# One stage for projection, routing and powers, and fp32 merged maxima rounded by ScalarE in the wide attention

## The diff under test

In the wide attention the merge writes fp32 (`both`); ScalarE rounds it to bf16 (`round_maxima`); VectorE turns it after the maximum of the next unit (`turn`). `residual_projection` and `grouped_routing_stage` become one stage, `project_and_route_stage`: the logits come first on TensorE, the parameters of the powers are loaded ahead of `o`, and VectorE interleaves sums, routing and powers.

```diff
+    TURN_AT = {u + 1: c for u, c in MAX_AT.items()}
+        both = st.sb("both", [P, NC, heads, TPC])
@@ scalar
+            def round_maxima(i, c):
+                act.wait_ge(merged, NC * i + c + 1)
+                nc.scalar.activation(nmax[:, c, 0:heads * TPC].rearrange("p (h t) -> p h t", h=heads), both[:, c, :, :], ACT.Copy
+                                     ).then_inc(rounded, 1)
@@ scalar, body
+                    if TURN_AT.get(u) == 1:
+                        round_maxima(i, 1)
+                    elif TURN_AT.get(u) == 0 and not final:
+                        round_maxima(i + 1, 0)
                     exp(i, u + 1, first)
@@ vector
-                V.tensor_tensor(nmax[:, c, 0:heads * TPC].rearrange("p (h t) -> p h t", h=heads), half_max[:, 0, :, tiles],
-                                half_max[:, 1, :, tiles], ALU.min).then_inc(merged, 1)
-                dve.wait_ge(merged, NC * i + c + 1)
+                if any_before:
+                    dve.wait_ge(rounded, NC * (i - 1) + c + 1)
+                V.tensor_tensor(both[:, c, :, :], half_max[:, 0, :, tiles], half_max[:, 1, :, tiles], ALU.min).then_inc(merged, 1)
+
+            def turn(i, c, any_before):
+                dve.wait_ge(rounded, NC * i + c + 1)
                 if any_before:
                     dve.wait_ge(shift_out, DMA * BLOCKS * (NC * (i - 1) + c + 1))
                 V.transpose(nmaxT[:, c, :], nmax[:, c, :]).then_inc(max_ready, 1)
@@ vector, after the maximum of unit u
+                    if TURN_AT.get(u) == 1:
+                        turn(i, 1, not first)
+                    elif TURN_AT.get(u) == 0 and not final:
+                        turn(i + 1, 0, True)
...
-def residual_projection(nc, name, o_d, w, bias, s, beside):
-def grouped_routing_stage(nc, ident, xnT, w, bias, cT_d):
+def project_and_route_stage(nc, ident, o_d, w, bias, s, xnT, router, router_bias, cT_d, beside):
@@ sync
+            sp.dma_start(wr[:], router).then_inc(router_in, DMA)
+            sp.dma_start(router_b[:], broadcast_rows(router_bias)).then_inc(router_in, DMA)
             sp.dma_start(wt[:], w.rearrange("(k p) d -> p k d", p=P)).then_inc(consts, DMA)
             sp.dma_start(bias_b[:], broadcast_rows(bias)).then_inc(consts, DMA)
+            job.load(sp)
             for i in range(NCH):
                 if i >= 2:
                     sp.wait_ge(projected, i - 1)
                 sp.dma_start(o[:, i % 2, :, :], ...).then_inc(o_loaded[i % 2], DMA)
-                if i == 0:
-                    job.load(sp)
+            sp.wait_ge(b_copied, NT // 8)
+            sp.dma_start(cT_d[:, :], cT[:]).then_inc(stored, DMA)
             job.store(sp)
@@ tensor: transpose of the router's weights, 32 tiles of logits, then the 8 projections as before, then the 32 transposes of `parts`
@@ vector
             job.begin(dve, nc)
-            dve.wait_ge(consts, 2 * DMA)
             for k in range(3):
                 job.double(k)
-            for i in range(NCH):
-                take(i)
-                if i + 3 < job.LOG:
-                    job.double(i + 3)
-                elif i + 3 == job.LOG:
-                    job.weigh()
+            dve.wait_ge(consts, 2 * DMA)
+            group_scores()
+            compare_groups()
+            take(0)
+            rank_groups()
+            take(1)
+            find_best()
+            take(2)
+            mark_best()
+            take(3)
+            weights()
+            take(4)
+            split_weights()
+            take(5)
+            for k in range(3, 5):
+                job.double(k)
+            take(6)
+            job.double(5)
+            take(7)
+            for n in range(NT // 8):
+                dve.wait_ge(b_turned, n + 1)
+                V.tensor_copy(cT[:, n * 8 * P:(n + 1) * 8 * P]..., trb[:, n % 2, :, :]).then_inc(b_copied, 1)
+                if n < 2:
+                    job.double(6 + n)
+            for k in range(8, job.LOG):
+                job.double(k)
+            job.weigh()
```

More of the change, by code:

```diff
@@ L203, in wide_attention_stage @@
         small = st.ps("small", [P, CH])
-        names = ("w_loaded", "w_stored", "all_hi", "all_lo", "consts", "made", "hi_ready", "lo_ready", "v_ready", "peeked", "maxed", "merged",
+        names = ("w_loaded", "w_stored", "all_hi", "all_lo", "consts", "made", "hi_ready", "lo_ready", "v_ready", "peeked", "maxed", "merged", "rounded",
                  "max_ready", "scored", "exped", "added", "weighed", "read_out", "summed", "sums_read", "inverted", "normed")
-        (w_loaded, w_stored, all_hi, all_lo, consts, made, hi_ready, lo_ready, v_ready, peeked, maxed, merged,
+        (w_loaded, w_stored, all_hi, all_lo, consts, made, hi_ready, lo_ready, v_ready, peeked, maxed, merged, rounded,
          max_ready, scored, exped, added, weighed, read_out, summed, sums_read, inverted, normed) = (st.sem(n) for n in names)
@@ L527, in _ @@
             act.wait_ge(all_lo, 3 + BATCH)
+            act.wait_ge(consts, 4)
+            round_maxima(0, 0)
             exp(0, 0, True)
@@ L569, in then @@
                 def then(u):
-                    c = MAX_AT.get(u)
-                    if c == 1:
+                    if MAX_AT.get(u) == 1:
                         merge(i, 1, not first)
-                    elif c == 0 and not final:
+                    elif MAX_AT.get(u) == 0 and not final:
                         merge(i + 1, 0, True)
+                    if TURN_AT.get(u) == 1:
+                        turn(i, 1, not first)
+                    elif TURN_AT.get(u) == 0 and not final:
+                        turn(i + 1, 0, True)
                 for s in range(STEPS):
@@ L599, in _ @@
                     merge(0, 0, False)
+                elif m == PER_HALF:
+                    turn(0, 0, False)
             iterations(dve, body)
@@ L976, in _ @@
             iterations(dve, body)
-def residual_projection(nc, name, o_d, w, bias, s, beside):
+def project_and_route_stage(nc, ident, o_d, w, bias, s, xnT, router, router_bias, cT_d, beside):
     KH = o_d.shape[0] // P
-    with Stage(nc, name) as st:
+    E = 32
+    PARTS = 3
+    with Stage(nc, "out0") as st:
         o = st.sb("o", [P, 2, KH, CH])
@@ L985, in residual_projection @@
         y = st.sb("y", [P, 2, TPC, D])
+        wr, wT = st.sb("wr", [E, D]), st.sb("wT", [P, E])
+        router_b = st.sb("router_b", [P, E])
+        score, pick, tmp = (st.sb(n, [P, NT, E]) for n in ("score", "pick", "masked"))
+        comb = st.sb("comb", [P, NT, E])
+        rest = st.sb("rest", [P, NT, E])
+        parts = st.sb("parts", [P, NT, PARTS, E], BF16)
+        ident16 = st.sb("ident16", [P, P], BF16)
+        best = st.sb("best", [P, NT, 8])
+        gs = [st.sb(f"gs{n}", [P, NT * 8]) for n in range(5)]
+        pair, pair2 = st.sb("pair", [P, NT, 8, 8]), st.sb("pair2", [P, NT, 8, 8])
+        before = st.sb("before", [P, 8, 8])
+        rank = st.sb("rank", [P, NT, 8])
+        red = st.sb("red", [P, NT])
+        cT = st.sb("cT", [PARTS * E, TOK], BF16)
         acc = st.ps("acc", [P, 2, TPC, D])
+        lg = st.ps("lg", [P, NT, E])
+        turned_w = st.ps("turned_w", [P, E])
+        trb = st.ps("trb", [PARTS * E, 2, 8, P], BF16)
         job = beside(st)
@@ L989, in residual_projection @@
         o_loaded = [st.sem(f"o_loaded{n}") for n in range(2)]
+        names = ("router_in", "made", "table_stored", "w_turned", "w_ready", "logits", "route_step", "scored", "parts_ready", "b_turned", "b_copied")
+        (router_in, made, stored, w_turned, w_ready, logits, route_step, scored, parts_ready, b_turned, b_copied) = (st.sem(n) for n in names)
         block = st.block()
@@ L1000, in _ @@
                              ).then_inc(o_loaded[i % 2], DMA)
-                if i == 0:
-                    job.load(sp)
+            sp.wait_ge(b_copied, NT // 8)
+            sp.dma_start(cT_d[:, :], cT[:]).then_inc(stored, DMA)
             job.store(sp)
+            sp.wait_ge(stored, DMA)
+        @block.gpsimd
+        def _(pool):
+            nc.gpsimd.memset(before[:], 1.0).then_inc(made, 1)
+            nc.gpsimd.tensor_copy(ident16[:], ident[:]).then_inc(made, 1)
+            pool.wait_ge(made, 2)
+            nc.gpsimd.affine_select(out=before[:], in_=before[:], compare_op=ALU.is_ge, fill=0.0, base=-1,
+                                    pattern=[[1, 8], [-1, 8]], channel_multiplier=0).then_inc(made, 1)
         @block.tensor
         def _(pe):
+            pe.wait_ge(router_in, 2 * DMA)
+            nc.tensor.transpose(turned_w[:], wr[:], ident[0:E, 0:E]).then_inc(w_turned, 1)
+            pe.wait_ge(w_ready, 1)
+            for t in range(NT):
+                last = nc.tensor.matmul(lg[:, t, :], xnT[:, t * P:(t + 1) * P], wT[:], start=True, stop=True)
+            last.then_inc(logits, 1)
             pe.wait_ge(consts, 2 * DMA)
@@ L1016, in _ @@
                 last.then_inc(projected, 1)
+            pe.wait_ge(made, 3)
+            pe.wait_ge(parts_ready, 1)
+            for t in range(NT):
```

(129 more changed lines are left out.)

## What the kernel has to compute

```python
x = L0_attn_x                                   # (4, 1024, 128)
xn = _layernorm(x)
# s = L0 attention of xn
q, k, v = split_heads(x @ w_q), split_heads(x @ w_k), split_heads(x @ w_v)
attn = softmax(einsum('bnqd,bnkd->bnqk', q, k) * HEAD_DIM ** -0.5)
o = einsum('bnqk,bnkd->bnqd', attn, v)
y = o @ w_proj + b_proj + x                     # then a layer norm
# g = silu of the L0 experts of xn: sigmoid(xn @ gate_w.T), the gate bias added for the choice,
# 4 of 8 groups, 8 of 32 experts, weights scaled to a sum of 2.5
x = x + s * g
...
# block 2's attention part is a convolution with C * A**t * B, t = 0 .. 1023:
# the "powers", which depend on weights alone
A_t = jnp.power(A_c[None, :], t[:, None])
kernel = (C_c[None, :] * A_t * B_c[None, :]).T
```

## The kernel as it stood

| | us |
|---|---|
| time, median of 3 (lowest, highest) | 3628.3 (3626.35, 3632.51) |
| profiled execution: its own time; its span | 3630.93; 3629.2 |
| TensorE busy, whole span | 2859.4 (79%) |
| TensorE busy from 55 to 1355 us (wide attention) | 1226.02 of 1300, granted clock 0.99 |
| VectorE, ScalarE, GpSimd busy in the same stretch | 828.82, 668.07, 1136.85 |
| TensorE idle before `look` (L380), released by `half_max` (L540) | 44.2 in 41 waits, longest 1.4 |
| merge (L545), 64 times: shortest, median, longest | 0.168, 1.306, 2.162 |
| logits of the routing (L1381), TensorE | 13.9 |

### Its profile

The page is one execution under the profiler, slowest core; times in us unless marked ns, Lnnn a source line. Parts: engine busy times, 40 slices in busy tenths (PEclk is TensorE's granted clock), DMA queues, the critical chain, the costliest instruction groups (busy, mean ns, idle before and its releaser), DMA issues. The chain is left out here.

```text
span 3629.2 us, 66635 instructions
## 1 busy us (share of the span) xinstructions
PE 2859.4 (79%) x21131; PEld 1281.1 (35%) x21132; DVE 2360.4 (65%) x3384; ACT 1829.8 (50%) x2921; POOL 1515.0 (42%) x1109
## 2 busy tenths in 40 slices
PE   3999999999999967399954599999969911383993
PEld 1333333333333326233323122222236611162771
DVE  5666666666666625688885799999923357134662
ACT  2555555555555530144462399999944450144431
POOL 0889989989989970100000001101016603560000
PEclk9999999999999988599986699999989955696995
DMA  2011111111111115200003322222121123113002
GB/s 82 29 46 41 53 46 40 54 44 42 54 40 45 53 48 209 55 1 1 0 2 100 82 52 52 55 55 53 45 84 45 42 76 115 36 42 86 9 12 63
DMA packets 265382, 189.66 MB, mean 52 GB/s; under 512 B 149056, under 2 KB 210872, under 8 KB 264322
## 3 DMA queue, kind: packets, MB, share of 16 engines
q1 hardware_dynamic: 257154, 174.25, 16.9%
q0 software_dynamic: 8128, 14.18, 1.2%
HBM read 105.28 MB, written 67.62 MB: 48 GB/s over the span
## 5 line engine op out<-in xcount | busy, mean ns | idle before, releaser
L329 POOL TENSOR_TENSOR attn_esum<-attn_esum,attn_prob 128x1024 f32<-128x1024 f32 x384 | 903.1, 2352 | 41.3 <-ACT attn_prob L480 17.8
L540 DVE TENSOR_REDUCE attn_half_max<-attn_peek 128x2 f32<-128x1024 f32 x512 | 627.6, 1226 | 397.7 <-PE attn_peek L380 393.9
L480 ACT ACTIVATE attn_prob<-attn_score 128x1024 f32<-128x1024 f32 x512 | 512.4, 1021 | 297.3 <-PE attn_score L363 297.3
L827 ACT ACTIVATE attn_prob<-attn_score 128x512 f32<-128x512 f32 x1024 | 556.3, 596 | 72.8 <-PE attn_score L777 58.6
L844 DVE TENSOR_REDUCE attn_half_max<-attn_peek 128x2 f32<-128x1024 f32 x512 | 583.7, 1217 | 11.4 <-PE attn_peek L763 11.2
L410 PE MATMUL attn_acc<-attn_prob,attn_v 128*64 128x512 f32 x2048 | 487.9, 597 | 0.1
L793 PE MATMUL attn_acc<-attn_prob,attn_v 128*32 128x256 f32 x4096 | 328.1, 392 | 12.0 <-ACT attn_out L819 10.6
L1755 POOL DMA_INDIRECT sorted_x<-attn_sent_rows,attn_send x64 | 62.6, 978 | 555.6 <-PE attn_score L777 520.3
L763 PE MATMUL attn_peek<-attn_ke,attn_qe 48*128 48x512 bf16 x1024 | 203.0, 394 | 48.0 <-DMA attn_ke<-k 33.3
L380 PE MATMUL attn_peek<-attn_hi 64*128 64x512 f16 x1024 | 200.3, 388 | 44.2 <-DVE attn_half_max L540 44.2
L777 PE MATMUL attn_score<-attn_qe,attn_ke 49*128 49x512 bf16 x1024 | 200.8, 389 | 7.7 <-ACT attn_prob L827 5.8
(11 more groups left out here) (450 smaller groups left out, 4524.4 us busy)
## 6 DMA issues: line engine op xcount, KB each, us to landing
attn_xb<-attn_x_all SPq DMA_DIRECT2D x66, 256.0 KB, 2.5
attn_invB<-inv SPq DMA_DIRECT2D x64, 256.0 KB, 4.0
o<-attn_out SPq DMA_DIRECT2D x32, 512.0 KB, 2.7
out_o<-o SPq DMA_DIRECT2D x8, 2048.0 KB
mix_f<-picked SPq DMA_DIRECT2D x16, 512.0 KB, 7.1
experts_x<-sorted_x SPq DMA_DIRECT2D x112, 65.0 KB
attn_qe<-q SPq DMA_DIRECT2D x192, 32.0 KB
attn_ke<-k SPq DMA_DIRECT2D x192, 32.0 KB
```

What stands on the lines that cost most here:

```text
L329: nc.gpsimd.tensor_tensor(own, before, prob[:, u % NPROB, :, :], ALU.add).then_inc(added, 1)
L480: nc.scalar.activation(prob[:, u % NPROB, :, :], score[:, u % 2, :, :], ACT.Exp).then_inc(exped, 1)
L540: V.tensor_reduce(half_max[:, half, :, t], peek[:], AX.X, ALU.max, negate=True).then_inc(maxed, 1)
L827: nc.scalar.activation(prob[:, n % NPROB, :], score[:, n % RING, :], ACT.Exp).then_inc(exped, 1)
```

## Measured

Change in run time: -1.5%.

| | before | after |
|---|---|---|
| time, median of 4 (lowest, highest), us | 3629.07 (3626.35, 3632.51) | 3573.28 (3571.87, 3576.06) |
| ratio, 95% interval | | 0.9847 (0.983 to 0.9864) |
| profiled execution: its own time; its span | 3630.93; 3629.2 | 3574.13; 3572.4 |
| wide attention ends, joined (or projection) stage begins | 1354.73 | 1344.13 |
| experts' stage begins | 1518.55 | 1462.64 |

The kernel is 55.8 us faster. In the two profiled executions, whose spans differ by 56.8 us, the experts' stage begins 55.9 us earlier: 10.6 us come from the wide attention and 45.3 us from the joined stage. What lies behind differs by 0.9 us, less than repeated executions of one kernel differ among themselves.

A forecast was written before the change was run, and what follows sets the result against it. The prediction gave the joined stage and the attention each its own limit: VectorE's work plus waits, and TensorE's waits behind the merge. 3628 - 40 - 23 = 3565 us, 8 times in 10 between 3538 and 3598.

The forecast's parts named there:

- The joined stage: Projection with powers and routing joined: VectorE's two loads fill each other's waits, 124 us instead of 163.82, 40 us less.
- The sum: Joined stage, 124 us: about 11 until first parameters, 90.4 VectorE work, 8 gaps, 6 waits, 8.4 at the end.
- 8 + 6 us: Joined stage: some 8 us of gaps between chained instructions, about 6 us while the last three sums wait for TensorE.
- The last 8.4 us: End of the joined stage: from the store of the powers to the next stage, 8.4 us.
- One reading behind the forecast: Projection stage before the change: it takes 97.35 us and mostly waits for `o` to arrive.
- The merge: Wide attention: with fp32 output the merge takes 0.17 us, so about 35 us of TensorE's 44.2 us of waits return.
- The turn: Wide attention: moved a unit later, it costs 0.4 us for each of 31 items, 12 us.
- the attention's 23 us: Wide attention: net gain of 23 us, about 35 us returned less 12 us charged, called uncertain.
- The strongest way to a slower kernel: Wide attention: fp32 merges still wait, later turn costs 128 us, joined stage returns 40; about 3715 us, chance of slower 0.03.

## Review

### Why the time fell, and where the prediction was right and wrong

The main cause is the joined stage. Projection with powers and routing took 163.8 us as two stages and take 118.5 us as one; with the joined stage alone, and the attention as before, the kernel took 3586.8 us, 43.9 us less than the 3630.7 beside it. The other 10.6 us come from the place of the turn in the wide attention, not from the fp32 maxima.

**The joined stage: 40 us forecast, 45.3 measured; the mechanism held.** The forecast was that VectorE's two loads fill each other's waits, 90.4 us in all. VectorE was busy for 90.0 us. The sum had 11 us until the first parameters; they took 6.9 (1344.13 to 1351.00), because before they were issued behind the first 2 MB of `o`: VectorE began 7.5 us after the issue of the last of them began, and 2.6 us after it when they went ahead of `o`. This is most of the 5 us that were missed. Gaps and waits were 8 + 6 us in the forecast and 13 in the trace (103.1 from the first instruction of the powers to the last, less 90.0 busy); 5.1 of them were waits for projections, which were 18.8 us before. The last 8.4 us from the powers' store to the next stage became 8.5.

Against the two stages the ledger is: 5.5 us less at the head, 18.9 less for the routing's own loads and logits (1452.08 to 1471.00 before), 5.1 less for its store and barrier, and 15.8 less in VectorE's stretch (76.5 + 42.4 before, 103.1 now), 45.3 together. With VectorE in series inside the joined stage it took 138.8 us and VectorE waited 26.8 us for projections: 20 us of the 45 need the interleaving. One reading behind the forecast was loose, that the projection stage mostly waits for `o` to arrive. TensorE was busy for 63.9 of its 97.35 us; it waited for `o` for 11.5 us at the start, but later only for 3.6 us (1.74 and 1.90). VectorE waited for the parameters, 12.4 us from the stage's start, and then for TensorE's projections.

**The merge: 0.17 us forecast with an fp32 output; this step failed.** The forecast saw that the merge, which takes the minimum of the maxima's two halves (`half_max`), ends with GpSimd's running addition, and took the bf16 output for the reason. The fp32 merges have the same median, 1.304 us against 1.306, and 63 of 64 end within 0.03 us of an addition's end, as before. With the merge as a reduction that reads one view of `half_max`, fp32 output and all else equal, all 64 take 0.17 us and the kernel takes 3549.9 us. So the type did not make it wait. That the second operand in SBUF did fits every row, but the run changed the operation along with the operands, and the two were not tried apart. The trace of before held two hints. The 0.168 us that the forecast took as the price of an fp32 merge was a bf16 merge, the only one of the 64 with no addition beside it. And the remainder (`attn_lo`) wrote f16 beside GpSimd's work 124 of 128 times, with one operand from PSUM, and always took 0.65 to 0.69 us, so a 16-bit output alone did not make VectorE wait.

The Trainium skill, "SBUF — State Buffer", section "Who interferes with whom", states that a VectorE instruction with two SBUF inputs contends with a GpSimd instruction that reads SBUF, and that one with at most one SBUF input, outside the modes that use both ports, does not. The runs agree: beside GpSimd's additions the merge took 1.30 us in the median with two such inputs, 0.17 us with one.

**The turn: 12 us of loss forecast; this step failed too, and what it missed is the gain.** The turn (the transpose of the merged maxima) moved behind the maximum of the next unit. The forecast let this cost 0.4 us in each of 31 items, by an estimate of how much time the maxima's trip through DRAM to `shift` had to spare. The turn began 1.66 us behind the merge's end where it had begun 0.13 behind it (in one item), and yet the waits for `shift` came to 1.1 us in all, five waits of at most 0.3: the trip had more to spare than the estimate gave it. What the forecast left out: the turn stood between the late merge and the next maximum, and with its semaphore steps it cost about 0.34 us there (0.13 from the merge's end to the turn, 0.21 the turn). Once an item, on the path to TensorE's next look at scores, that is an estimate of 32 x 0.34 = 10.9 us; in one item that was followed TensorE's wait before the look fell from 1.00 to 0.67 us, and the attention became 10.6 us shorter. With the merge in bf16, nothing for ScalarE to round, and only the turn moved, the kernel took 3575.9 us, a ratio to before of 0.9844 against 0.9847 with the whole change; with the turn in its old place and all else as in that kernel, it took 3586.8.

**The sum.** 40 + 23 = 63 us were forecast and 55.8 came. That 3573 us lies near 3565 owes something to chance: the attention's 23 us were a gain of 35 and a loss of 12, neither of which happened, and the joined stage gave 5 us more than forecast where the attention gave 12 less. A gain of 35 us was there to be had: with the one-view merge and the later turn together the attention ended 35.8 us earlier than before; what the merge alone gives with the turn in its old place no run shows. The strongest way to a slower kernel rested on two things; the first, that fp32 merges wait all the same, was true, and the second, that the later turn costs 2 us in each half, was not.

### What to carry to other kernels

Two stages that are each short of work for the same engine are worth joining, but nearly half of the gain here came from interleaving their work on that engine: put each piece where the other would wait. When a small VectorE instruction ends with what GpSimd happens to run, count its operands in SBUF before its bytes; here a reduction over a view with the two operands innermost did the same work with one. Whatever follows a late instruction but is not needed at once belongs behind the next urgent one: moving the turn gave all that the attention won here.

### What the runs showed of the hardware that was not expected

An eight-column fp32 `tensor_tensor` of two SBUF operands took up to 2.19 us beside a GpSimd addition of 2.4 us, and ended with it; as a `tensor_reduce` of the same sixteen numbers it took 0.17 us, 0.2 to 1.3 us into an addition. The profile counts that wait as busy time of VectorE: no wait is listed before or in the merge, and only the spread of its durations, 0.17 to 2.19 us for one shape, gives it away.
